# One sequence ahead: the first sequence's recurrence begins while the second sequence's tokens are at their experts

**Profile.** How to read it: one execution, slowest core, us unless ns; L and a number is a source line. 1 busy time by engine, 2 the same in 40 slices (tenths; PEclk the granted TensorE clock), 3 DMA queues, 4 the chain that set the end, 5 groups by cost and what they waited for, 6 DMA issues and landing times.

```text
span 456.5 us, 4060 instructions
## 1 busy us (share of the span) xinstructions
PE 310.9 (68%) x1120; PEld 168.8 (37%) x1120; DVE 317.1 (69%) x568; ACT 185.3 (41%) x240; POOL 319.7 (70%) x212
## 2 busy tenths in 40 slices
PE   0199453778769786897788875975103999999800
PEld 0155221323224332342233342524102777888600
DVE  6567839999999999999999999477800223222116
ACT  1015575337638474583636730172100333332202
POOL 6769804999999996999889996347771155544522
PEclk9999975799899997999979989797555999999965
DMA  4501738985996079941999100031112144342043
GB/s 94 107 18 84 335 73 300 316 328 153 305 370 204 11 206 340 368 99 39 264 397 289 36 0 0 0 105 53 48 33 68 34 125 130 99 130 67 17 139 142
DMA packets 37368, 67.65 MB, mean 148 GB/s; under 512 B 7659, under 2 KB 8244, under 8 KB 37094
## 3 DMA queue, kind: packets, MB, share of 16 engines
q1 hardware_dynamic: 33958, 61.82, 42.9%
q0 software_dynamic: 2816, 4.57, 3.5%
q10 hardware_dynamic: 576, 1.05, 0.7%
HBM read 57.59 MB, written 11.08 MB: 150 GB/s over the span
## 4 chain that ended last, share of the span: by engine, by line
PE 29%; DVE 29%; issue 16%; POOL 9%; DMA 8%; ACT 7%; SPq 0%; ACTq 0%; DVEq 0%; POOLq 0%; PEldq 0%
PE ps L1060 28%; DVE h_ring L973 12%; DVE ps L960 5%; POOL g_ring L473 4%; DMA big<-in_W 4%; POOL x_rows L492 2%; DMA a_ring<-y_tok 2%; ACT a_ring L654 1%; DVE tok L795 1%; DVE h_ring L1047 1%; DVE ps L944 1%; POOL big L434 1%; POOL a_ring L465 1%; DMA big<-in_emb_gate,idx 1%; POOL y_tok L504 1%
## 5 line engine op out<-in xcount | busy, mean ns | idle before, releaser
L473 POOL TENSOR_TENSOR g_ring<-h_ring,big 128x1024 f32<-128x1024 f32 x64 | 149.2, 2357 | 18.0 <-DVE h_ring L973 14.7
L1060 PE MATMUL ps<-g_ring,ident 128*128 128x512 f32 x256 | 129.0, 637 | 0.0
L973 DVE TENSOR_TENSOR_SCAN h_ring<-a_ring,ps 128x1024 f32<-128x1024 f32 x40 | 90.9, 2282 | 6.6 <-issue 5.8
L1060 PE MATMUL ps<-big 128*128 128x128 f32 (+1 forms) x448 | 75.9, 327 | 3.5 <-DMA big<-in_W 1.1
L504 POOL DMA_INDIRECT y_tok<-big,dest_i x40 | 38.9, 972 | 53.6 <-DVE big L1030 43.0
L1060 PEld LDWEIGHTS ps<-g_ring,ident 128*128 128x128 f32 x256 | 51.6, 202 | 53.2 <-issue 45.7
L465 POOL TENSOR_TENSOR a_ring<-du,big 128x1024 f32<-128x1024 f32 x24 | 56.6, 2357 | 20.8 <-DVE du L946 16.1
L1060 PE MATMUL ps<-split,sel 96*128 96x512 bf16 x112 | 36.9, 390 | 46.3 <-DVE h_ring L973 42.5
L1060 PEld LDWEIGHTS ps<-big 128*128 128x128 f32 x448 | 60.0, 194 | 16.8 <-issue 5.8
L690 ACT ACTIVATE big<-ps,b_sb 128x640 f32<-128x640 f32 x32 | 25.4, 795 | 74.8 <-PE ps L1060 74.8
L973 DVE TENSOR_TENSOR_SCAN h_ring<-ps,a_ring 128x1024 f32<-128x1024 f32 x24 | 54.5, 2272 | 1.3 <-ACT ps L651 1.3
(11 more groups left out here) (161 smaller groups left out, 344.4 us busy)
## 6 DMA issues: line engine op xcount, KB each, us to landing
big<-bc_dram SPq DMA_DIRECT2D x88, 512.0 KB, 11.1
big<-in_W SPq DMA_DIRECT2D x16, 256.0 KB, 3.2
x_rows<-big SPq DMA_DIRECT2D x1, 2600.0 KB, 9.6
big<-x_rows SPq DMA_DIRECT2D x8, 325.0 KB, 3.0
y_tok<-big SPq DMA_DIRECT2D x1, 2048.0 KB, 14.0
a_ring<-y_tok SPq DMA_DIRECT2D x4, 256.0 KB, 5.5
a_ring<-y_tok ACTq DMA_DIRECT2D x4, 256.0 KB, 6.6
out<-h_ring SPq DMA_DIRECT2D x4, 256.0 KB, 2.4
```

Source lines behind the costliest of these rows:

```text
L473: v.tensor_tensor(g_ring[:, u % GU, :], h_ring[:, u % GU, :], row_slot(u, 1), ALU.mult)\
L973: v.tensor_tensor_scan(h_ring[:, n % GU, :], decay, added, 0.0, ALU.mult, ALU.add)\
L1060: return v.matmul(out_ap, lhsT, rhs, start=start, stop=stop)
```

**Starting point.**

| what | value |
|---|---|
| time, median of 3 runs (range) | 456.38 us (455.9 to 457.01) |
| the profiled execution: its time, its span | 458.21 us, 456.5 us |
| VectorE (DVE) busy | 317.1 us, 69% |
| GpSimd (POOL) busy | 319.7 us, 70% |
| TensorE (PE) busy | 310.9 us, 68% |
| ScalarE (ACT) busy | 185.3 us, 41% |
| mean granted TensorE clock | 0.878 |
| moved by DMA | 67.65 MB, mean 148 GB/s |

**Reference program.**

```python
h = tok_ref(x)                                   # gated embedding, one of five experts by the gate
h = h + attn_ref(layernorm(h))                   # two layers of a state space recurrence, decoder
h = h + moe(layernorm(h))                        # 8 experts, top 2, capacity 640

def tok_ref(ids):
    data, gate = emb_table[ids], gate_table[ids] * d
    frac = (1e9 * gate - floor(1e9 * gate)) / 1e9
    mask = (arange(d) < gate) + frac
    eidx = clip(floor_divide(mask.sum(-1), d // 5), 0, 4)
    y_all = einsum('bsd,eod->bseo', data * mask, expert_w) + expert_b
    return einsum('bseo,bse->bso', y_all, one_hot(eidx, 5))

def attn_ref(h_in):
    for i in range(2):
        Bm, Cm = h_in @ W_B[i] + b_B[i], h_in @ W_C[i] + b_C[i]
        dt = softplus(h_in @ W_dt[i] + b_dt[i])
        a = exp(dt[..., None] * -exp(A_log[i]))
        u = (dt * h_in)[..., None] * Bm[:, :, None, :]
        h = scan(a, u)                           # h[l] = a[l] * h[l - 1] + u[l], per sequence, channel, state
        y = gelu(einsum('bln,bldn->bld', Cm, h) + D_skip[i] * h_in)
        h_in = h_in + layernorm(y @ W_mix[i] + b_mix[i]) * ln_g[i] + ln_b[i]
    return h_in @ W_dec + b_dec
```

**Modification.**

- Embeddings are gathered in three batches (4, 4 and 8 tiles) with one gate computation each; the masks of tiles 8 to 15 stay on GpSimd, behind its constants.
- Each tile's first four experts have a PSUM bank of their own (four banks in rotation for the first sequence, two for the second); the fifth expert of a group goes to a bank of its own by a separate function, with a separate combining step.
- Phase 0 waits only for the hT of the first sequence. Tiles 8 to 11 are placed around the projections and the step size of phase 0, tiles 12 to 15 and the normalisation of groups 2 and 3 inside phase 0. The rows of B and C whose slots hold masks and transposed tiles wait for the last experts.
- The addition of the decoder's bias moves from VectorE to one TensorE matmul per decoded bank.
- The selection matrix has 32 columns and is read as a broadcast weight; DRAM is zeroed from a source of 640 columns, read as a broadcast.

```diff
-        sel = sb("sel", [P, NSPLIT * NS, P], BF16)
+        sel = sb("sel", [P, NSPLIT * NS], BF16)
...
-        bdec_bc = sb("bdec_bc", [P, D])
+        bdec = sb("bdec", [1, D])
+        one_row = sb("one_row", [1, P])
...
-        z = h_ring[:, 2:4, :].rearrange("p a b -> p (a b)").rearrange("p (j d) -> p j d", d=D)
+        z = [ap.rearrange("p (j d) -> p j d", d=D) for ap in (h_ring[:, 2, :], work[:, 1, :])]
...
-        zero = big[:, 4:14, :].rearrange("p a b -> p (a b)")[:, 0:ROWS * (D + 2) // P]
+        zero = big[:, 4, 0:ST * D]
...
+        BATCHES = (range(TPG), range(TPG, TPS), range(TPS, NT))
...
+        def tile_bank(j):
+            return bank(1 + j % 4 if j < TPS else 4 + j % 2)
+
+        def last_bank(g):
+            return bank((5, 6, 6, 6)[g])
+
+        def xT_bank(g):
+            return bank(7 if g == NG - 1 else 0)
+
+        def sel_w(c):
+            return sel[0:96, c:c + 1].broadcast_to([96, P])
...
+        FREE_FROM_START = 14 - (-len(ROWS_USED)) % NS
...
-            sp.wait_ge(emb_in[1], 16 * NT // NSEQ)
-            sp.dma_start(x_rows.rearrange("(p n) d -> p (n d)", p=P), zero).then_inc(zeroed, 16)
-            sp.dma_start(y_tok.rearrange("(p n) d -> p (n d)", p=P), zero[:, 0:TOPK * T * D // P]).then_inc(zeroed, 16)
+            sp.wait_ge(emb_in[2], 16 * len(BATCHES[2]))
+            for rows, width in ((x_rows, ROWS // P // 10 * (D + 2)), (y_tok, HALF)):
+                rows_ = rows.rearrange("(p n) d -> p (n d)", p=P).rearrange("p (r c) -> p r c", c=width)
+                sp.dma_start(rows_, zero[:, None, 0:width].broadcast_to([P, rows_.shape[1], width]))\
+                    .then_inc(zeroed, 16)
...
-                if p == 0:
-                    sp.wait_ge(y_tok_ready, 2 * NG)
-                    sp.wait_ge(zeroed, 16 * 2)
                 for i, (u, is_c) in enumerate(ROWS_USED):
                     if u // NS != p:
                         continue
+                    if i == FREE_FROM_START:
+                        sp.wait_ge(e4_ready, NG)
+                        sp.wait_ge(zeroed, 16 * 2)
                     if i >= NS:
                         wait_row_used(sp, ROWS_USED[i - NS])
...
-                part_ = sel[:, n0:n1, :]
-                return v.affine_select(part_, part_, [[-1, n1 - n0], [0, P]], ALU.not_equal, 1.0, -32 * k - n0, 1)
+                                         bass.IndirectOffsetOnAxis(ap=idx[:, j:j + 1], axis=0)).then_inc(emb_in[b], 16)
+
+            def select_rows(k):
+                return v.affine_select(sel[:, :], sel[:, :], [[-1, NSPLIT * NS]], ALU.not_equal, 1.0, -32 * k, 1)
...
             gather(0)
...
             gather(1)
-
-            pool.wait_ge(gates_ready, 2)
-            for g in range(NG // 2, NG):
-                mask(v, own, g)
+            gather(2)
             v.memset(zero, 0.0).then_inc(zero_ready, 1)
-            for k in range(3):
-                own.link(select_rows(1, NSPLIT * NS, k))
             own.link(v.affine_select(tri[:, :], ones_bf[:, :], [[1, P]], ALU.is_gt, 0.0, 0, -1))
             v.tensor_tensor(after[:, :], tri[:, :], ones_bf[:, :], ALU.subtract)
             v.iota(iota_e[:, :], [[1, NE]], 0, 0, allow_small_or_imprecise_dtypes=True).then_inc(consts_ready, 1)
+
+            pool.wait_ge(gates_ready, len(BATCHES))
+            for g in range(NG // 2, NG):
+                mask(v, own, g)
...
                 if g >= 2:
-                    act.wait_ge(y_tok_ready, 2 * (g - 1))
-                v.activation(xT[g % 2], bank(0), ACT.Copy).then_inc(xT_copied, 1)
+                    act.wait_ge(e4_ready, g - 1)
+                v.activation(xT[g % 2], xT_bank(g), ACT.Copy).then_inc(xT_copied, 1)
...
-            copy_xT(0)
-            for g in range(NG):
-                take_first(g, 0)
-                if g + 1 < NG:
-                    copy_xT(g + 1)
-                take_first(g, 1)
-                if g > 0:
-                    normalise(g - 1)
-                if g > 1:
-                    copy_hT(g - 2)
-            normalise(NG - 1)
+            def take_first(*tiles):
+
+                for j in tiles:
+                    act.wait_ge(gates_ready, min(j // TPG, 2) + 1)
+                    act.wait_ge(y_tok_ready, j + 1)
+                    v.activation(tok[:, j, :], tile_bank(j)[:, 0:D], ACT.Copy, scale=oh[:, j, 0:1])\
+                        .then_inc(first_taken, 1)
...
+            copy_xT(0)
+            take_first(0, 1)
+            copy_xT(1)
+            take_first(2, 3, 4, 5, 6, 7)
+            normalise(0)
+            copy_hT(0)
+            copy_xT(2)
+            normalise(1)
+            take_first(8)
+            copy_hT(1)
+            take_first(9)
+            abs_and_relu(0)
+            take_first(10)
+            log_part(0)
             b_and_c(0)
-            abs_and_relu(0)
+            take_first(11)
             second_part(0)
-            log_part(0)
-            for g in range(NG - 2, NG):
-                copy_hT(g)
+            copy_xT(3)
...
+                if p == 0:
+                    pieces[0] = [lambda: take_first(12)]
+                    pieces[1] = [lambda: take_first(13), lambda: normalise(2), lambda: take_first(14, 15)]
+                    pieces[2] = [lambda: copy_hT(2)]
+                    pieces[3] = [lambda: normalise(3)]
+                    pieces[6] = [lambda: copy_hT(3)]
                 for n in range(NS):
                     decay(n)
                     for piece in pieces.get(n, []):
...
-            def combine(g, pr_):
-
-                dve.wait_ge(first_taken, 2 * g + pr_ + 1)
...
-                for e in range(1, ET):
...
-                        ins = v.scalar_tensor_tensor(tok[:, j, :], y, oh[:, j, e:e + 1], tok[:, j, :],
-                                                     ALU.mult, ALU.add)
-                        if e == ET - 1 and r == 1:
-                            ins.then_inc(combined, 1)
-                        else:
-                            done[r] = own.mark(ins)
-                own.need(done[0])
-                dve.wait_ge(combined, 2 * g + pr_ + 1)
...
+            def combine(*tiles):
+
+                for j in tiles:
+                    dve.wait_ge(first_taken, j + 1)
+                    for e in range(1, ET - 1):
+                        ins = v.scalar_tensor_tensor(tok[:, j, :], tile_bank(j)[:, e * D:(e + 1) * D], oh[:, j, e:e + 1],
+                                                     tok[:, j, :], ALU.mult, ALU.add)
+                        if e < ET - 2:
+                            own.link(ins)
+                    ins.then_inc(combined, 1)
+
+            def combine_last(g):
+                dve.wait_ge(e4_ready, g + 1)
+                dve.wait_ge(combined, TPG * (g + 1))
+                for q in range(TPG):
+                    j = TPG * g + q
+                    last = v.scalar_tensor_tensor(tok[:, j, :], last_bank(g)[:, q * D:(q + 1) * D],
+                                                  oh[:, j, ET - 1:ET], tok[:, j, :], ALU.mult, ALU.add)
+                last.then_inc(e4_done, 1)
+                dve.wait_ge(e4_done, g + 1)
+                moments(g).then_inc(var_ready, 1)
...
+            def weights():
...
             gates(0)
             mask(v, own, 0)
+            gates(1)
             mask(v, own, 1)
-
...
-            gates(1)
-            for g in range(NG):
-                combine(g, 0)
-                if g > 0:
-                    shift(g - 1)
-                combine(g, 1)
-                moments(g).then_inc(var_ready, 1)
-            shift(NG - 1)
+            combine(0, 1, 2, 3)
+            combine_last(0)
+            combine(4)
+            shift(0)
+            gates(2)
+            combine(5, 6, 7)
+            combine_last(1)
+            shift(1)
+            combine(8, 9)
+            weights()
+            combine(10)
...
-                dve.wait_ge(bdec_added, 1)
+                dve.wait_ge(z_ready, g + 1)
...
+            dve.wait_ge(hT_ready, NG // NSEQ)
+            step_size(0)
             first_rest(0)
+            combine(11)
+            combine_last(2)
             second_rest(0)
-
-            dve.wait_ge(z_ready, NG)
-            v.tensor_tensor(tok[:, :, :], tok[:, :, :], bdec_bc[:, None, :].broadcast_to([P, NT, D]), ALU.add)\
-                .then_inc(bdec_added, 1)
-            step_size(0)
-            dve.wait_ge(hT_ready, NG)
...
+                if p == 0:
+                    pieces[0] = [lambda: shift(2), lambda: combine(12, 13)]
+                    pieces[1] = [lambda: combine(14, 15), lambda: combine_last(3)]
+                    pieces[2] = [lambda: shift(3)]
...
-            pe.wait_ge(weights_in, 16 * N_LOADS)
-            pe.wait_ge(filled, 1)
-            mm(bank(7)[:, 0:NL], mean_w[:, :], cols[:, 2, :]).then_inc(bmix_mean, 1)
-
             def transpose_x(g):
                 pe.wait_ge(masked[g // 2], g % 2 + 1)
-                if g > 0:
+                if g == NG - 1:
```

(197 more changed lines are left out.)

**Predicted.** VectorE was taken to bound the recurrence, with one serial chain before it. The terms summed as 456.4 - 12.8 (earlier first scan) + 8 (given back in phase 0) = 451.6 us; predicted 451.5 us, range 445.5 to 457.0.

**After the run.** The kernel now needs 1.6% more time.

| kernel | median (runs; range) | ratio to the kernel before, 95% interval |
|---|---|---|
| before | 456.68 us (4; 455.9 to 457.01) | |
| changed | 465.38 us (4; 460.44 to 465.86) | 1.0159 [1.0129, 1.019] |

The account below looks back on a forecast made before the run.

Parts of the forecast that it names:

- The tail gains nothing: decoder-bias matmuls fall where TensorE waits: Last phase: the decoder-bias matmuls were taken to fall into TensorE's waits, with no gain and no cost in the sum.
- The start of the recurrence: Before phase 0's scans: the shortened serial chain was to bring the first scan at 62 us, 12.8 earlier.
- the 43 forecast: Front: first sequence's hT at 43 us, TensorE needing until 35 for eight tiles, some 8 us of work behind.
- From hT to the first scan: Front: 19 us against 18.1 before, without the bias addition but with tiles 8 to 11 threaded between.
- The work given back inside phase 0: Phase 0: tiles 12 to 15 cost 7 us of VectorE and about 1 us of waits, 8 in the sum.
- The way to slower that I named: Phase 0: VectorE pieces wait on ScalarE, which waits on TensorE; four waits cost 12.4 us, giving 463 us; slower overall 0.17.
- My own terms: Whole kernel: first scan 12.8 us earlier, 8 us given back in phase 0, nothing gained in the tail.

**Why the prediction was wrong.**

I forecast 451.5 us, 4.9 us faster; measured were 465.38 us, 8.7 us slower.

- **Main cause.** The change also moves the addition of the decoder's bias from one VectorE instruction ahead of the first scan to four TensorE matmuls in the last phase, and puts them in front of work that VectorE or ScalarE waits for. The first pair stands ahead of the decoder: its 3.78 us and a decoder of 3.78 us instead of 2.66 made VectorE, full until then, wait 3.5 us, and the last scan came at 297.1 us instead of 293.3 although everything had been 2.4 us early. The second pair stands between the router's positions and the last mixing. With the four matmuls moved to places where TensorE waits (behind the residual of the third phase, and behind the last variance) the kernel took 455.93 us against 457.35 of the kernel before; with them left out 457.08; with them alone put into the kernel before 463.98. By the ratios (1.0159 against 0.998) their place costs 1.8%, some 8 us: about 5.8 us by the first pair and 2.4 by the second, each within some 2 us, by a run that moved only the first (458.66 us, ratio 1.0033). In the traces the first place costs 2.2 us where pair and decoder met a granted clock of 1.00 and 6.2 us where they met 0.50, so the size of the loss depends on the clock; one of the changed kernel's four executions was 5 us faster than the rest, but it was not traced.
- **The step that failed** is "The tail gains nothing: decoder-bias matmuls fall where TensorE waits", which put the four matmuls at no cost and named no wait of TensorE that they would fall into. The trace of the kernel before has such waits: TensorE waits 2.78 us before 268.95 us and 1.87 us before 308.74, and neither wait is where the change puts the matmuls. In front of the decoder and in front of the mixing TensorE follows on within 0.1 us. Instead of nothing, the matmuls cost some 8 us.
- **The start of the recurrence** was forecast with the first scan at 62 us and came at 65.4 (74.8 before), 3.4 us late; the path was right, its terms were not. That the first sequence's hT was there at 44.3 us, near the 43 forecast, is in part luck. TensorE was through the eight tiles at 31.7 us instead of 35, but hT came 12.6 us behind them instead of 8: VectorE computed the gates of the third batch ahead of the combining of tiles 5 to 7, and their moments were ready only at 39.2 us. From hT to the first scan I put 19 us and it took 21.1. The experts of tile 9 stand ahead of the projections (45.81 us), and those of tile 12 between two spreads of B, where VectorE waited 1.7 us.
- **The work given back inside phase 0** was put at 8 us and measured 6.9 (first scan 9.4 us earlier, fourth scan 2.5 us earlier). The way to slower that I named, inserted VectorE pieces that wait on ScalarE, did not come about: VectorE waited 0.2 us there. That its 463 us lies near the measured time is a coincidence.
- **What the reordering itself is worth.** Without the loss of the bias matmuls the changed kernel is about 0.3 us (ratio 0.9995 [0.9974, 1.0016], without the bias) to 1.4 us (0.998 [0.9961, 0.9999], with the matmuls moved) faster than the kernel before, and the first of these is not clear of noise. My own terms, corrected by the measured starts, leave 2.5 us. They are corrected by one early execution. In six traces of kernels with the new front the first rows landed at 11.5 to 13.9 us, the first scan came at 65.3 to 67.5 us, and the lead on the one trace of the kernel before, at the last phase, was 0.5 to 2.6 us: least in the three where the rows landed last. Why they land later in some executions stays open.

**What to carry to other kernels.**

When a change moves a small operation to another engine, look up that engine's own gaps in the trace at the very place where the instruction will stand in its order: a queue that is idle a third of the time can have no gap there, while a wait of 2.8 us lies a few instructions away. An addition of 2.2 us taken from VectorE, which limits the recurrence, cost some 8 us on TensorE, because VectorE and ScalarE waited for what stood behind it in TensorE's order. And when work is moved into a stage whose limit is one full engine, only the work that leaves that engine or its idle time before the stage counts: 6.9 of 9.4 us of earlier start were paid back at once. A lead of a few us is read from several executions: here the start of one and the same front moved by 2 us between them.

**What the runs showed of the hardware.**

A pair of float32 matmuls of 512 columns takes about as long over one row as over 128: 1.98 against 1.88 to 1.96 us for four passes at a granted clock of 1.00. The Trainium skill says in "TensorE: Matmul & The Clock Gate", Part 3 (Packing small matmuls), that with fewer than 128 rows most of the array sits idle; these times agree, since a bias by a one-row matmul costs the time of a full one.

Unexpected was what came behind such a pair. With TensorE busy without a gap, the granted clock fell from 1.00 to 0.72 and 0.65 in the changed kernel in the two stretches behind the last pair (307.6 to 310.2 and 310.2 to 313.0 us), and the mixing took 2.76 us instead of 1.96. The kernel before with the bias on TensorE had 0.51 there and 3.67 us, the changed kernel with only the first pair moved 0.69 and 3.23 us. In two kernels whose pair went over 128 rows it stayed at 1.00 there, and the mixing took 1.88 us. But behind a one-row pair moved after the last variance it stayed at 1.00 too, and with the first pair moved the kernel over 128 rows was no faster than over one (459.74 against 458.66 us): the fall came a little later, to 0.58 over the decoder. The kernel before, which has no one-row pair, shows such a fall as well: 1.00 from 291.8 to 293.5 us, then 0.65 and 0.50 until 297.0, with TensorE busy throughout. Whether the single row is the reason is not shown.
